# Moving the first two slots' row maxima into the projection of an attention and feed-forward kernel, with x and the constants loaded another way

## The diff under test

The maxima of slots 0 and 1 are found during the projection: of the 22 units of each, up to eight run in every chunk of batches 5, 6 and 7, between the products on TensorE and between the remainders on VectorE, which adds the mask. They share one buffer of two banks, taken from the projection's own, whose transposes and values now have one bank each. The pieces of slots 0, 1 and 2 are loaded a few at a time behind the stores. x is loaded through ScalarE's queue. The weights of the later stages are loaded at the start, and the sums of the output weights are made in batch 4. The ones under the keys are written by VectorE as 32-bit words that hold two bfloat16 ones, before the weights are copied, and two of the four copies go to ScalarE. The loops over the last batches are unrolled. The functions that make the products, the maxima, their split into three rows and their sending move unchanged from the attention stage into a class, Maxima, that both stages use; the diff shows its `take` and the projection.

```diff
 LOWEST = -3.0e38
+TWO_ONES = 1.0019378662109375
...
 
+UNITS = [((h,), qt) for qt in range(CT, TILES) for h in range(QUAD)]
+UNITS += [(tuple(range(h, h + 2)), qt) for qt in (3, 2) for h in range(0, QUAD, 2)]
+UNITS += [(tuple(range(QUAD)), 1)]
+TURN = 2
+UNITS.insert(TURN, (tuple(range(QUAD)), 0))
+NU = len(UNITS)
+RBANKS = 2
+LOADS = 16 * (2 * len(TERMS) + 1)
+AHEAD = 5
+STEPS_IN = 8
+
 
...
+def load_piece(sp, quads, qk_parts, v_rows, b, j, first, end):
+
+    qs, ks, vq, loaded = quads
+    for d in range(first, end):
+        if d == 2 * len(TERMS):
+            sp.dma_start(vblocks(vq)[:, j, :, :].rearrange("p t v -> p (t v)"), v_quads(v_rows, b)[j])\
+                .then_inc(loaded[j], 16)
+            return
+        i = d // 2
+        dst, r, part = ((qs, 0, TERMS[i][0]), (ks, HEADS * HD, TERMS[i][1]))[d % 2]
+        r += j * QUAD * HD
+        sp.dma_start(dst[i:TROWS:len(TERMS), j, :, :],
+                     qk_parts[b, r:r + QUAD * HD, part, :].rearrange("(n h) s -> h n s", h=HD))\
+            .then_inc(loaded[j], 16)
+
+
...
+    def take(self, dve, unit, shown, v, e, i):
+
+        heads, qt = UNITS[i]
+        dve.wait_ge(self.rows_made, NU * v + i + 1)
+        if qt < 2:
+            dve.tensor_reduce(self.mx[:, e, heads[0]:heads[-1] + 1, qt], self.span(unit, i), AX_X, ALU.max)\
+               .then_inc(self.rows_max, 1)
+            return
+        width = (qt + 1) * P
+        for k, (h, row) in enumerate(zip(heads, self.span(unit, i))):
+            taken = dve.tensor_tensor_reduce(
+                out=shown[:, i % 2, k * CHUNK:k * CHUNK + width], in0=row, in1=self.causal[:, SEQ - width:SEQ],
+                scale=1.0, scalar=LOWEST, op0=ALU.add, op1=ALU.max, accum_out=self.mx[:, e, h, qt:qt + 1])
+        taken.then_inc(self.rows_max, 1)
+
...
         ps_qk = pb("p_ps_qk", [P, QKM, CHUNK], F32)
-        ps_v = pb("p_ps_v", [P, 2, 2, D], F32)
+        ps_v = pb("p_ps_v", [P, 2, D], F32)
+        ps_m = pb("p_ps_m", [P, RBANKS, CHUNK], F32)
+        ps_x = ps_m[0:QUAD * TILES, 1, 0:P]
+
+        def ahead(b, c, s):
+
+            k = (CHUNKS * (b - AHEAD) + c) * STEPS_IN + s if isinstance(b, int) else -1
+            return divmod(k, NU) if 0 <= k < 2 * NU else None
 
         w_loaded = sem("p_w_loaded")
-        w_packed = sem("p_w_packed")
+        w_packed = [sem(f"p_w_packed{c}") for c in range(KC)]
...
+        def pack(copy, qk, c):
+            return copy(wqk[:, c, qk * QKM // 2:(qk + 1) * QKM // 2, :].rearrange("p m (n h) -> p (m n) h", h=HD),
+                        w[:, c, :, qk * HD:(qk + 1) * HD])
+
+        def load_x(eng, b, c):
+            eng.dma_start(x_rows[:, c, :, :],
+                          x[b].rearrange("(t p) d -> p t d", p=P)[:, c * CT:(c + 1) * CT, :])\
+               .then_inc(x_loaded[c], 16)
...
                                  v_sb[:, c, :, :, :].rearrange("p j t v -> p j (t v)"))\
                         .then_inc(v_stored[c], 16)
 
+                PLAN = {(2, 0): (0, 0, 3), (2, 1): (0, 3, 6), (3, 0): (0, 6, 9), (3, 1): (0, 9, 13),
+                        (4, 0): (1, 0, 3), (4, 1): (1, 3, 6), (5, 0): (1, 6, 9), (5, 1): (1, 9, 13),
+                        (6, 1): (2, 0, 4), (7, 0): (2, 4, 8), (7, 1): (2, 8, 13)}
+
                 def turn(b, last):
                     for c in range(CHUNKS):
-                        if not last:
-
-                            sp.wait_ge(xt_made, b * CHUNKS + c + 1)
-                            load_x(b + 1, c)
+                        if (b, c) == (BATCH - 1, CHUNKS - 1):
+                            load_piece(sp, quads, qk_parts, v_rows, 0, *PLAN[b, c])
                         store(b, c)
-
-                for c in range(CHUNKS):
-                    load_x(0, c)
+                        if (b, c) in PLAN and (b, c) != (BATCH - 1, CHUNKS - 1):
+                            load_piece(sp, quads, qk_parts, v_rows, 0, *PLAN[b, c])
+                        if (b, c) == (6, 1):
+                            maxima.send(sp, 0, 0)
+
+                for c in range(KC):
+                    sp.dma_start(w[:, c, :, :], w_qkv[:, c * P:(c + 1) * P, :].rearrange("n p e -> p n e"))\
+                        .then_inc(w_loaded, 16)
+                load_weights(sp)
                 turn(0, False)
                 turn(1, False)
                 for c in range(CHUNKS):
 
                     sp.wait_ge(parts_stored[c], 16 * QKM)
                     sp.wait_ge(v_stored[c], 16)
-                for j in range(2):
-
-                    load_quad(sp, quads, qk_parts, v_rows, 0, j)
...
-                for c in range(CHUNKS):
-                    sp.wait_ge(parts_stored[c], 16 * QKM * BATCH)
-                    sp.wait_ge(v_stored[c], 16 * BATCH)
+                for b in range(2, BATCH):
+                    turn(b, b == BATCH - 1)
 
             @block.gpsimd
             def _(pool):
                 identity(pool, ident, ident_done)
                 pool.memset(mask16[:, :, :], 0.0).then_inc(const_done, 1)
-                for j in range(QUADS):
-
-                    pool.wait_ge(const_done, 1 + j)
-                    pool.memset(ks[TROWS:P, j, :, :], 1.0).then_inc(const_done, 1)
-                pool.wait_ge(const_done, 1 + QUADS)
+                pool.wait_ge(const_done, 1)
 
                 pool.affine_select(out=mask16[:, :, :], in_=mask16[:, :, :], compare_op=ALU.is_ge, fill=NEG,
                                    base=0, pattern=[[0, QUAD], [-1, P]], channel_multiplier=1).then_inc(const_done, 1)
...
@@ -201,7 +360,10 @@
                                                ALU.subtract).then_inc(lo_done, 1)
 
                 turn(0)
-                with pool.Fori(1, BATCH) as b:
+                with pool.Fori(1, AHEAD - 1) as b:
+                    turn(b)
+                cut()
+                for b in range(AHEAD - 1, BATCH):
                     turn(b)
 
...
                     dve.memset(v_sb[:, c, :, :, :].rearrange("p j t (n v) -> p (j t) n v", v=HD)
                                [:, :, 0:VBLOCKS:3, :], 1.0).then_inc(ones_done, 1)
+                key_ones = ks[TROWS:P, :, :, :].rearrange("p j n s -> p j (n s)").bitcast(F32)
+                for j in range(QUADS - 1):
+                    dve.memset(key_ones[:, j, :], TWO_ONES)
                 dve.wait_ge(w_loaded, 16 * KC)
                 for qk in range(2):
-                    for c in range(KC):
-                        dve.tensor_copy(
-                            wqk[:, c, qk * QKM // 2:(qk + 1) * QKM // 2, :]
-                            .rearrange("p m (n h) -> p (m n) h", h=HD),
-                            w[:, c, :, qk * HD:(qk + 1) * HD]).then_inc(w_packed, 1)
+                    pack(dve.tensor_copy, qk, 0).then_inc(w_packed[0], 1)
+                dve.memset(key_ones[:, QUADS - 1, :], TWO_ONES)
+
                 def turn(b):
                     for c in range(CHUNKS):
                         u = b * CHUNKS + c
 
-                        dve.wait_ge(lo_done, u * QKM)
-                        for m in range(QKM):
+                        def unit(s):
+                            if ahead(b, c, s):
+                                v, i = ahead(b, c, s)
+                                maxima.take(dve, ps_m[:, :, :], shown, v, v, i)
+                                if v and i == TURN:
+                                    maxima.split(dve, ps_x, 0)
+
+                        def remain(m):
+                            if not isinstance(u, int) or u:
+                                dve.wait_ge(lo_done, (u - 1) * QKM + m + 1)
                             dve.wait_ge(hi_done, u * QKM + m + 1)
                             dve.tensor_tensor(rest[:, m, :], ps_qk[:, m, :], parts[:, c, m, 0, :],
                                               ALU.subtract).then_inc(rest_done, 1)
 
+                        if isinstance(b, int) and (b, c) == (AHEAD, 0):
+                            dve.wait_ge(wsum_done, 1)
+                            dve.wait_ge(maxima.causal_made, 2)
+                        unit(0)
+                        unit(1)
+                        remain(0)
+                        unit(2)
+                        remain(1)
+                        unit(3)
+                        unit(4)
+                        unit(5)
+                        remain(2)
+                        unit(6)
+                        unit(7)
+                        remain(3)
+                        if isinstance(b, int) and (b, c) == (AHEAD - 1, 0):
+                            dve.wait_ge(wsum_cut, 2)
+                            dve.tensor_reduce(residual.wsum[:, :], wide.rearrange("p n i -> p i n"), AX_X, ALU.add)\
+                               .then_inc(wsum_done, 1)
+
                 turn(0)
-                with dve.Fori(1, BATCH) as b:
+                with dve.Fori(1, AHEAD - 1) as b:
+                    turn(b)
+                for b in range(AHEAD - 1, BATCH):
                     turn(b)
 
...
+                def keep_x(b, c, k):
```

(218 more changed lines are left out.)

281 lines of the change are left out of this document (128 added, 153 removed).

## The computation

```python
# x: (8, 1024, 256); W_qkv: (16, 256, 48); 16 heads of 16
qkv = jnp.einsum('bsd,ndh->bnsh', x, W_qkv)
q, k, v = jnp.split(qkv, 3, axis=-1)
attn = jnp.einsum('bnqh,bnkh->bnqk', q, k) * scale
mask = -10000000000.0 * (1.0 - jnp.tril(jnp.ones((S, S))))
attn = softmax(attn + mask, axis=-1)
out = jnp.einsum('bnqk,bnkh->bnqh', attn, v)
out = jnp.einsum('bds,nhd->bsd', out.reshape(B, -1, S), W_out)
x = layernorm(x + out)
x = layernorm(x + ffn(x))      # 9 paths of 256-64-256, one picked per row
```

## The kernel as it stood

| what | value |
|---|---|
| median of 3 runs | 1554.53 us (1553.85 to 1555.71) |
| profiled execution, its own time | 1557.27 us |
| span of the profile | 1555.6 us |
| busy: PE, DVE, ACT, POOL | 94%, 71%, 62%, 29% |
| maxima's products (L857), masked maxima (L789), all 32 slots | 385.9 us, 652.5 us |

### One profiled run, no edit

The page is one execution under the profiler, slowest core; times in us unless marked ns, Lnnn a source line. Parts: engine busy times, 40 slices in busy tenths (PEclk is TensorE's granted clock), DMA queues, the critical chain, the costliest instruction groups (busy, mean ns, idle before and its releaser), DMA issues. The chain is left out here.

```text
span 1555.6 us, 25379 instructions
## 1 busy us (share of the span) xinstructions
PE 1458.1 (94%) x8282; PEld 661.4 (43%) x8282; DVE 1104.5 (71%) x2645; ACT 957.7 (62%) x2103; POOL 445.2 (29%) x565
## 2 busy tenths in 40 slices
PE   5979978999999999999999999999988999999995
PEld 3645641333333333333333333333323656666664
DVE  3212239788888888888888888888733788788775
ACT  3635630777777777777777777777775455555432
POOL 5423430211113313213224124124234152222212
PEclk9989985999999999999999999999999999999997
DMA  4887864032364483383383373473632821110001
GB/s 121 267 272 259 270 222 99 26 97 61 101 149 82 118 167 88 111 163 98 110 148 116 118 134 108 126 138 92 118 45 64 151 68 55 55 48 20 28 27 41
DMA packets 166753, 178.19 MB, mean 115 GB/s; under 512 B 26397, under 2 KB 135784, under 8 KB 166632
## 3 DMA queue, kind: packets, MB, share of 16 engines
q1 hardware_dynamic: 166632, 176.70, 44.0%
HBM read 109.79 MB, written 66.06 MB: 113 GB/s over the span
## 5 line engine op out<-in xcount | busy, mean ns | idle before, releaser
L761 ACT ACTIVATE a_probs<-a_ps_s 128x512 f32<-128x512 f32 (+3 forms) x1536 | 648.1, 501 | 232.1 <-PE a_ps_s L934 228.5
L789 DVE CUSTOM_DVE_ANT_0 h_space<-a_ps_m,a_causal 128x640 f32<-128x640 f32 (+5 forms) x768 | 652.5, 888 | 121.1 <-PE a_ps_m L857 107.4
L934 PE MATMUL a_ps_s<-s_qs,s_ks 99*128 99x512 bf16 (+3 forms) x1536 | 406.0, 329 | 6.3 <-ACT a_probs L761 4.5
L857 PE MATMUL a_ps_m<-s_ks,s_qs 96*128 96x512 bf16 (+3 forms) x1536 | 385.9, 338 | 22.5 <-DVE a_mx L789 8.0
L716 POOL TENSOR_SCALAR_AFFINE_SELECT a_probs<-a_probs 128x512 f32<-128x512 f32 x256 | 163.2, 637 | 662.6 <-ACT a_probs L761 662.6
L892 PE MATMUL a_ps_o<-a_probs,s_vq 128*32 128x512 f32 (+3 forms) x3072 | 328.1, 498 | 5.7 <-POOL a_probs L716 3.7
L934 PEld LDWEIGHTS a_ps_s<-s_qs,s_ks 99*128 99x128 bf16 x1536 | 137.2, 97 | 331.0 <-ACT a_probs L761 241.9
L857 PEld LDWEIGHTS a_ps_m<-s_ks,s_qs 96*128 96x128 bf16 x1536 | 130.0, 99 | 201.9 <-DVE a_mx L789 69.3
L226 DVE TENSOR_TENSOR p_rest<-p_ps_qk,h_space 128x512 f32<-128x512 f32 x64 | 44.3, 692 | 154.8 <-ACT h_space L251 154.8
L1403 PE MATMUL f_ps_o<-f_w,f_hm 128*128 128x256 f32 (+1 forms) x640 | 151.1, 384 | 0.9 <-DVE f_y L1310 0.9
L1403 PEld LDWEIGHTS f_ps_o<-f_w,f_hm 128*128 128x128 f32 (+1 forms) x640 | 121.4, 192 | 27.4 <-issue 8.4
(11 more groups left out here) (124 smaller groups left out, 1213.6 us busy)
## 6 DMA issues: line engine op xcount, KB each, us to landing
qk_parts<-h_space SPq DMA_DIRECT2D x64, 384.0 KB, 2.9
s_qs<-qk_parts SPq DMA_DIRECT2D x192, 128.0 KB, 2.8
s_ks<-qk_parts SPq DMA_DIRECT2D x192, 128.0 KB, 2.8
v_rows<-h_space SPq DMA_DIRECT2D x16, 896.0 KB, 5.4
s_vq<-v_rows SPq DMA_DIRECT2D x32, 448.0 KB, 4.4
f_x_in<-in_L_attn_x_dram SPq DMA_DIRECT2D x16, 512.0 KB, 6.2
heads_out<-a_o_sb SPq DMA_DIRECT2D x128, 64.0 KB
f_x_in<-in_L_attn_x_dram SPq DMA_DIRECT2D x8, 1024.0 KB, 9.0
```

Source lines behind the costliest of these rows:

```text
L761: act.activation(probs[:, st % PB, h, 0:width], ps_s[:, n % BANKS, 0:width], ACT.Exp, scale=SCALE).then_inc(exps[h % 2], 1)
L789: taken = dve.tensor_tensor_reduce(out=shown[:, i % 2, k * CHUNK:k * CHUNK + width], in0=row, in1=causal[:, SEQ - width:SEQ], scale=1.0, s ...
L857: last = pe.matmul(out, qs[0:TROWS, j, h, q], ks[0:TROWS, j, h, s:s + wide], start=k == 0, stop=mask is None)
L934: pe.matmul(ps_s[:, n % BANKS, 0:width], ks[0:MROWS, j, h, kt * P:(kt + 1) * P], qs[0:MROWS, j, h, q0:q0 + width], start=True, stop=True)\
```

## A guess before measuring

The prediction took TensorE to bound the projection and VectorE the stage of maxima. Its terms, 7 + 12 + 50 - 35 = 34 us, were taken as 40, giving 1514 us, between 1500 and 1532.

## On the chip

Faster: a run takes 3.3% less time than it did.

The changed kernel takes 1504.66 us, median of 4 runs (1500.58 to 1507.58), against 1555.12 us before (1553.85 to 1557.20): a ratio of 0.9672, with a 95% interval of 0.9642 to 0.9703, so 50 us less. The profiled execution took 1502.06 us, its span is 1500.3 us. The four times form two pairs, near 1501 us at a mean granted clock of 0.992 to 0.993 and near 1507 us at 0.988, and what parts them was not looked into.

What follows compares the result with a forecast made beforehand.

Steps and rivals of the forecast that it cites:

- The start: Start of the projection: the first product comes near 14 us instead of 21.67, 7 us less.
- x: Projection: with x in its own queue and the slots' loads spread, 12 of 17 us come back.
- The stage: Between projection and attention: of 55.6 us the stage of maxima goes, 50 us; a change of stage, 6 us, stays.
- What comes back: Chunks of the projection: the maxima's work adds 35 us, 24 for two slots' products, 11 for waits on one buffer.
- The other side, the clock: Last three batches: waits for VectorE drop the clock to 0.50, about 83 us more, near 1597 us; chance slower 0.05.

## Review

### Why the prediction was right, and where its terms were off

**The main cause.** The 50 us come from two things of nearly the same size, both ahead of the attention. With the maxima of slots 0 and 1 put back in their own stage alone, the changed kernel took 1528.0 us, 23.3 us more than 1504.7. With x back in SyncE's queue behind groups of 13 loads alone, it took 1527.9 us, 23.2 us more. With both back it took 1552.7 us, against 1556.9 us for the kernel before it, so all else of the change is worth 4 us beside those two. The 23.2 us are the price of the shared queue beside the rest of the change to the projection, not a loss that the kernel before had in full: with both put back, the projection takes 205.4 us from its first to its last product, 10 us more than before the change. About 10 us of the queue's worth thus make good what that rest would have lost, and the start of the projection, 10 us earlier, is a gain of its own beside them.

**The ledger.** Times in us, from the timelines:

| | before | changed, maxima apart | changed |
|---|---|---|---|
| first product | 21.67 | 11.17 | 11.33 |
| end of the last product | 217.31 | 193.67 | 220.87 |
| first scores of the attention | 274.35 | 247.02 | 223.17 |
| median time of the kernel in that comparison | 1555.91 | 1527.97 | 1504.66 |

Two lines of the kernel before and one of the changed kernel with the maxima apart, on which the table rests beside those shown above:

```profile
213.69 3.62 PE L307 MATMUL p_ps_v<-p_w,p_x_t 128*128 128x256 f32 x16
274.35 0.60 PE L934 MATMUL a_ps_s<-s_qs,s_ks 99*128 99x512 bf16 x2
...
11.17 6.15 PE L543 MATMUL p_ps_qk<-p_x_t,p_wqk 128*128 128x512 f32 x8
```

From the first to the second column the first scores come 27.3 us earlier, and the medians differ by 27.9; from the second to the third 23.9, and the medians differ by 23.3. The stretch up to the first scores accounts for the time.

**The start: 7 us predicted, 10.3 measured.** I had said that the first product would come near 14 us instead of 21.67, once GpSimd's memsets were gone from beside VectorE's copies of the weights, ScalarE took half of the copies, and the transposes no longer waited for the copies. It came at 11.33 us. With the memsets alone given back to GpSimd, VectorE's two copies took 6.69 us instead of 0.49 and ended with the memsets, but the first product still came at 12.97 us, and the time was 4.5 us more. So at the first product the memsets account for 1.6 of the 10.3 us. The other 8.7 us came with the rest of the new start: the first transposes ran at 6.72 us, where before they had waited until 16.80 us for VectorE's last copy, as this line of the kernel before shows, and ScalarE did half of the copies. Neither was undone alone, so how the 8.7 us divide is not shown.

```profile
16.80 1.94 PE L282 MATMUL p_ps_t<-s_ident,f_x_in 128*128 128x128 f32 x8 [16.80 <-DVE p_wqk L215]
```

ScalarE's copies took no longer beside the memsets (0.72 us for two, against 0.71). The Trainium skill, in SBUF — State Buffer, section "SBUF: two separate sides", says that a GpSimd instruction and a VectorE instruction in a 2-port mode, which a copy of fp32 within SBUF brings on, share one pair of ports as a lock held for a whole instruction, and that ScalarE never waits there. This trace agrees: each VectorE copy that began beside a memset of 3.6 us took 3.1 to 3.7 us and ended within 0.2 us after the end of a memset.

**x: 12 us predicted of 17 lost; the direction right, the remedy half right.** I had put the loss down to x landing behind the slots' loads in one queue, and counted on its own queue and on the spreading of the loads together. From the first to the last product the projection took 195.6 us before, and 182.5 us in the changed kernel with the maxima apart: 13.1 us back. What I had not seen is that the rest of the change makes the shared queue dearer: with x in it again behind the groups of loads, and the maxima apart, the projection took 205.4 us; which part of the change does that was not tested. Of the two remedies the queue does the work. With the loads in groups of 13 but x in ScalarE's queue the time was 1503.7 us, no loss that shows, though memory traffic reached 370 GB/s; with the loads spread but x in SyncE's queue it was 1512.7 us, 8 us more. What delays x is its place among SyncE's issues: 13 loads stood ahead of it from 62.79 to 72.17 us. The Trainium skill, in DMA: Bandwidth & Descriptors, section "Issuing engines are not separate DMA queues", says that a second issuing engine brings no bandwidth and saves only the time of issuing. The trace agrees that bandwidth was not the gain, but the time saved is not small here: it is a wait of 8 us for TensorE, twice.

**The stage: 50 us predicted to go, and a change of stage of 6 us to stay.** From the last product to the first scores it was 57.0 us before and is 2.3 us now; TensorE's wait at the change of stage is 2.0 us. So 54.7 us went, 4.7 us more than this term allowed.

**What comes back: 35 us predicted, 27 measured.** The last product ends 27.2 us later with the units in the chunks than without (220.87 against 193.67). I had taken 24 us of products, as a bound from all 32 slots, and 11 us of waits for the one buffer. The waits are 8.7 us (7.8 for masked maxima, 0.5 and 0.4 us beside), which leaves 18.5 us that the products add. Their busy time is 23.2 us, close to the bound, but busy spans of pipelined products overlap: in the timeline two products of a unit span 0.44 us from 125.83 us, and the next product starts 0.27 us after their start.

```profile
125.83 0.44 PE L150 MATMUL p_ps_m<-s_ks,s_qs 96*128 96x512 bf16 x2
126.10 1.93 PE L545 MATMUL p_ps_qk<-p_x_t,p_wqk 128*128 128x512 f32 x4
```

The busy time of a group is more than the time that it adds. I had allowed for less than the bound because it counts some products at half clock. That was not the reason: a product took 327 ns on average in the chunks, hardly less than the 338 ns over all slots before.

**The other side, the clock, didn't come.** The strongest way to a slower kernel was that the waits for VectorE would bring the granted clock to 0.50 through the last three batches. It stayed at 1.00 there, with TensorE busy 72.66 of 80.45 us in the first five chunks and its waits at most 1.4 us long. In the stage apart, with VectorE as the limit, it was 0.50 throughout (48.0 us, VectorE busy 44.33). Moving the units put them where the clock is full: the products of the units were 39.5 us of TensorE's busy time there, 515 ns each, and are 23.2 us here, 327 ns each. In the stage apart VectorE was the limit, so this halving need not have lengthened the stage; here it keeps down what comes back.

All four terms had the right sign. As measured they are 10.3 + 13.1 + 54.7 - 27.2 = 50.9 us, and the time fell by 50.5 us; the prediction had 7 + 12 + 50 - 35 = 34 us and allowed for 40. Each term was too cautious by 1 to 8 us, what comes back by the most, and 1504.66 us lies in the range of 1500 to 1532 us, 9 us under the middle forecast of 1514.

### What to carry to other kernels

A stage that one engine limits is worth spreading over the idle time that this engine has in a neighbouring stage, which another limits: here 55 us went and 27 came back. A load that the busiest engine waits for belongs in a queue where nothing stands ahead of it; check the order of issues before the bandwidth. When a small copy takes ten times its own length, look for what its neighbour engine does at that moment.

### What the runs showed of the hardware

VectorE's fp32 copies of 128x256 took 3.1 to 3.7 us each when they began beside GpSimd's memsets and 0.25 us without them, while ScalarE's equal copies took 0.36 us either way. VectorE wrote 32x2048 words of 32 bits in 1.76 us, where GpSimd's memset of the same bytes as 32x4096 bfloat16 took 3.6 us. A wait of 8 us for x was followed by transposes at twice their time (1.11 us for four instead of 0.60), at a granted clock of 0.50. Idles of at most 1.4 us between units left the clock at 1.00 over 80 us.
